# Row maxima sent from ScalarE's DMA queue, and small banks given to the user of the one left first

## Chip, cores and metric

The kernel runs on one core of a Trainium2 chip. The metric is device time in microseconds of one execution; the kernel before took 408.71 us in the median of three runs (405.86 to 409.57).

## What is computed

The reference is one transformer block with a modulation (adaLN) and a mixture of experts, over x of 4 x 512 x 128 in float32. Cut to what matters:

```
h = layernorm(x) * (1 + ca) + sa                 # the modulation comes from c
Q, K, V = h @ W_Q.T, h @ W_K.T, h @ W_V.T        # 16 heads of 8, rotary on Q and K
scores = Q @ K.T / sqrt(8), causal
attn = softmax(scores);  x = x + ga * (attn @ V) @ W_O.T
h = layernorm(x) * (1 + cb) + sb
x = x + gb * moe(h)                              # 8 experts, top 2, capacity 320, W1, gelu, W2
```

## The kernel before

The program is written by hand for five engines (TensorE PE, VectorE DVE, ScalarE ACT, GpSimd POOL, SyncE SP), each with its own stream of instructions; semaphores order them. One list, SCHEDULE (function schedule, line 78), sets the order of the attention's work. Every engine walks through this list and issues the items that concern it, so an engine that waits at one item holds up all its later ones.

The attention goes by batch (4) and by group of four heads (4 per batch): 16 groups, numbered 0 to 15. Q and K are split into three bf16 pieces, which are stored to DRAM (line 372) and loaded back (line 377) as stacks of 48 rows for each half of the heads, so that one matmul over 48 rows gives a product in higher precision. For each group the work is:

- **p1**: scores with queries on the partitions, in five units (matmuls of lines 666 and 674, out of stack_q and stack_k). DVE takes the row maxima from each unit (lines 1082 and 1086).
- **neg, mtr**: DVE writes the negated maxima as two bf16 pieces (lines 1097 and 1100). TensorE transposes them into a small PSUM bank (line 745). ScalarE copies them to neg_t (line 941). SyncE then sends them with two small transfers into two further rows of stack_q for each half (line 434), and each raises mrow_ld.
- **p2**: the scores once more, with keys on the partitions, over 50 rows. The two further rows subtract the maximum of each query. The first unit of p2 waits for mrow_ld. ScalarE takes the exponential of each unit (line 929).
- **pv, ot**: TensorE multiplies the exponentials by V (line 773) into a small bank, over four steps. ScalarE copies the result to o_t (line 935), which frees that bank.

The p1 units of group g + 1 run between the p2 units of group g. Scores use three pairs of PSUM banks in turn. All else (projections, transposes, the pv sums, output projection, router, ranks) shares the last two banks, the small banks: MISCB = 2, ps_misc, handed out ahead of time by misc_banks (lines 152 to 165). A user waits until the user before it in its bank has been read (semaphores misc_free0 and misc_free1; use_misc, line 643). While a pv sum is being built its bank is held and all others take the other one. In the kernel before the banks otherwise alternate.

SyncE's stream also holds the stores of the pieces, the stack loads, and later the loads of weights. Beside the first groups GpSimd sends fills of two DRAM buffers (slot_dram and back_dram, line 589), from its own DMA queue. Behind the attention follow the experts (lines 827 to 873), which the change does not touch.

Of the kernel before, what the change touches and what calls it, by code (L numbers as in the profile page):

```python
# [15 lines left out]
P = 128  # L16
# [5 lines left out]
NT = S // P  # L22
# [10 lines left out]
NG = H // GH  # L33
# [118 lines left out]
def misc_banks():  # L152


    bank, turn, uses, held, last = {}, {}, [0] * MISCB, None, 0
    for it in SCHEDULE:
        if it[0] in IN_MISC or it[0] == "pv" and it[2] == 0:
            last = 1 - last if held is None else 1 - held
            bank[it], turn[it] = last, uses[last]
            uses[last] += 1  # L160
            if it[0] == "pv":
                held = last
        elif it[0] == "ot":
            held = None
    return bank, turn


# [12 lines left out]
def block_kernel(nc, x, wq, wk, wv, wo, wr, w1, b1, w2, b2, c, wmod, cos, sin, out):  # L180
    with ExitStack() as ctx:
# [180 lines left out]
        def freed(key):  # L362
            return misc_free[MISC_BANK[key]]

        def reads(key):
            return MISC_TURN[key] + 1
# [19 lines left out]
        @block.sync  # L386
        def _(sp):
            sp.dma_start(c_sb[:, :], c).then_inc(c_ld, 16)
            sp.dma_start(x_sb[:, 0:NT, :], x[0].rearrange("(n p) d -> p n d", p=P)).then_inc(x_ld[0], 16)
            for i, w in enumerate((wq, wk, wv, wo)):  # L390
                sp.dma_start(w_raw[:, i, :], w).then_inc(w_ld, 16)
            sp.dma_start(wmod_sb[:, :], wmod).then_inc(wmod_ld, 16)
            sp.dma_start(cos_sb[:, :], cos).then_inc(table_ld, 16)
            sp.dma_start(sin_sb[:, :], sin).then_inc(table_ld, 16)
            sp.dma_start(x_sb[:, NT:2 * NT, :], x[1].rearrange("(n p) d -> p n d", p=P)).then_inc(x_ld[1], 16)

            for it in SCHEDULE:
                if it[0] == "store" and it[1] + it[2]:

                    b, side, i = it[1:]  # L400
                    sp.wait_ge((high_done, mid_done, piece_done)[i][side], b + 1)
                    store_piece(sp, b, side, i)
                elif it[0] == "store":
                    continue
                elif it[0] == "stack":

                    b, side = it[1:]
                    sp.wait_ge(piece_st[side], STORES * (b + 1))
                    if b >= 2:
                        sp.wait_ge(s2_full, UNITS * NG * (b - 1))  # L410
                    if b:
                        load_stack(sp, b, side, 0, SLOTS_H, stack_ld[b])
                    else:
                        load_stack(sp, 0, side, 0, PAIR, head_ld)
                    if (b, side) == (0, 0):
                        sp.wait_ge(half_done, 3)
                        sp.dma_start(halves[ROWT:P, :], halves[0:ROWT, :]).then_inc(half_ld, 16)
                    if (b, side) == (0, 1):
                        for i in range(2):
                            load_stack(sp, 0, i, PAIR, SLOTS_H, stack_ld[0])  # L420
                        sp.wait_ge(ones_done, 1)
                        for i in range(2):
                            for a in range(HALVES):
                                row = a * ROWT + KROWS
                                sp.dma_start(stack_k[i][row:row + MPIECES, :, :].rearrange("r h (n s) -> r (h n) s", s=P),
                                             ones_b[0:MPIECES, :].unsqueeze(1).broadcast_to([MPIECES, SLOTS_H * NT, P])
                                             ).then_inc(ones_ld, 16)
                elif it[0] == "mtr":
                    g = it[1]
                    b, s0, n = g // NG, (g % NG) * PAIR, MPIECES * PAIR * NT  # L430
                    sp.wait_ge(freed(it), reads(it))
                    for a in range(HALVES):
                        row = a * ROWT + KROWS
                        sp.dma_start(stack_q[b % 2][row:row + MPIECES, s0:s0 + PAIR, :]
                                     .rearrange("r h (n s) -> r (h n) s", s=P), neg_t[g % 2][a * n:(a + 1) * n, :]
                                     ).then_inc(mrow_ld[g % 4], 16)
                elif it == ("load",):
                    for b in range(2, B):
                        sp.dma_start(x_sb[:, b * NT:(b + 1) * NT, :],
                                     x[b].rearrange("(n p) d -> p n d", p=P)).then_inc(x_ld[b], 16)  # L440
                    sp.dma_start(b1_raw, b1.rearrange("e (f p) -> (e f) p", p=P)).then_inc(bias_ld, 16)
                    sp.dma_start(wr_sb[:, :], wr).then_inc(bias_ld, 16)

            def load_slots(e):
                sp.dma_start(xs[e % 2], slot_dram[e * SLOTS:(e + 1) * SLOTS, :].rearrange("(b p) r -> p b r", p=P)
                             ).then_inc(xs_ld[e % 2], 16)

            def load_w1(e):
                sp.dma_start(w1_sb[e % 2], w1[e]).then_inc(w1_ld[e % 2], 16)

            def load_w2(e):
                sp.dma_start(w2_sb[e % 2], w2[e].rearrange("(f p) d -> p f d", p=P)).then_inc(w2_ld[e % 2], 16)

            for i in range(2):
                sp.wait_ge(piece_done[i], B)
            for e in range(2):
                load_w1(e)
                load_w2(e)
            sp.wait_ge(s2_full, UNITS * NG * (B - 1))
            sp.dma_start(b2_bc, b2.rearrange("(o e) d -> o (e d)", o=1).broadcast_to([P, E * D])).then_inc(b2_ld, 16)  # L460

            for i in range(2):
                sp.wait_ge(sent[i], 16 * NT * TOPK * B // 2)
            sp.wait_ge(pv_done, GROUPS)
            load_slots(0)
            load_slots(1)
            for e in range(E):
                if e + 2 < E:
                    sp.wait_ge(xt_full, e + 1)
                    sp.wait_ge(dst_done, e + 1)  # L470
                    load_slots(e + 2)
                    sp.wait_ge(w1_done, e + 1)
                    load_w1(e + 2)
                if e >= 1 and e + 1 < E:
                    sp.wait_ge(y_full, 2 * e)
                    load_w2(e + 1)
            for i in range(2):
                sp.wait_ge(returned[i], 16 * SB * E // 2)
            for b in range(B):
                for k in range(TOPK):  # L480
                    sp.dma_start(back[b][:, k], back_dram[k * T + b * S:k * T + (b + 1) * S, :]
                                 .rearrange("(n p) d -> p n d", p=P)).then_inc(back_ld[b][k], 16)
            for b in range(B):
                if b % 2:
                    sp.wait_ge(mix_d, b // 2 + 1)
                else:
                    sp.wait_ge(mix_p, b // 2 + 1)
                sp.dma_start(out[b].rearrange("(n p) d -> p n d", p=P), x_sb[:, b * NT:(b + 1) * NT, :]
                             ).then_inc(out_st, 16)
            sp.wait_ge(out_st, 16 * B)  # L490
# [386 lines left out]
        def _(act):  # L877
# [7 lines left out]
            for it in SCHEDULE:  # L885
# [50 lines left out]
                elif kind == "mtr":  # L936
                    g = it[1]
                    m = full(it)[0:MPIECES * GH * NT, 0:P]
                    if g >= 2:
                        act.wait_ge(mrow_ld[(g - 2) % 4], 16 * HALVES * ((g - 2) // 4 + 1))  # L940
                    nc.scalar.copy(neg_t[g % 2][:, :], m).then_inc(freed(it), 1)
                elif kind == "ontr":
                    if it[1]:
                        act.wait_ge(misc_full, MISC["logit", it[1] - 1, 0, NT] + 1)
                    cols = slice(it[2] * P, it[3] * P)
                    nc.scalar.copy(on_t[:, cols], full(it)[:, cols]).then_inc(freed(it), 1)
                elif kind == "h2tr":
                    cols = slice(it[2] * P, it[3] * P)
                    nc.scalar.copy(h2_t[:, cols], full(it)[:, cols]).then_inc(freed(it), 1)
                elif kind == "gap":  # L950
                    b, lo, hi = it[1:]
                    act.wait_ge(gap_done, NT * b + hi)
                    nc.scalar.activation(gap_e[:, b, lo:hi], gap[:, b, lo:hi], ACT.Exp).then_inc(gape_done, hi - lo)
# [326 lines left out]
```

## Time and profile before

| | |
|---|---|
| median of three runs | 408.71 us (405.86 to 409.57) |
| profiled execution | 409.21 us, span 407.5 us, mean granted clock 0.821 |
| TensorE busy | 270.1 us, 66% of the span |
| VectorE busy | 232.7 us, 57% |
| GpSimd busy | 156.5 us, 38% |
| ScalarE busy | 144.1 us, 35% |
| chain that ended last, by engine | PE 44%, DVE 20%, DMA 11%, issue 9%, ACT 6% |
| transfer of the row maxima in that chain | 5% of the span |

The profile is of one execution. Busy time counts instructions on an engine; DMA issues and waits are not in it. The chain that ended last is followed back from the last instruction: at each step to what released it. The attention's groups run from about 50 to 273 us of the span, the experts from about 290 us to the end. A granted clock of 1.00 means TensorE's full 2.4 GHz, 0.50 means 1.2 GHz.

### The profile page before, as it was taken

What the parts mean: (1) busy time and instruction counts of PE and PEld (TensorE: products, weight loads), DVE (VectorE), ACT (ScalarE), POOL (GpSimd) and SP (SyncE); (2) the same over time, 40 slices, a digit from 0 to 9 for tenths busy, and PEclk for the clock granted to TensorE, in tenths of its full rate; (3) what the DMA queues carried; (4) which work ended last, traced back from release to release, by engine and by line L of the source; (5) the groups of instructions that cost most, each with busy time, mean ns of one, the idle gap of its engine ahead of it and who ended that gap; (6) DMA issues with size and microseconds to landing.
All of it is one profiled execution on the core that took longest, in us unless ns stands there. A gap on an engine that the chain in (4) does not pass through costs nothing.

```text
span 407.5 us, 6737 instructions
## 1 busy us (share of the span) xinstructions
PE 270.1 (66%) x2526; PEld 165.3 (41%) x2526; DVE 232.7 (57%) x576; ACT 144.1 (35%) x209; POOL 156.5 (38%) x191
## 2 busy tenths in 40 slices
PE   3343655079878585968988798976218999999300
PEld 2112222033333242342444344434107999999200
DVE  4589894036655466557868587427644554441045
ACT  2110133035273254273556455651105443333040
POOL 5351572000380015263322162266720366557622
PEclk9997858558886888686999699898558999999855
DMA  5078149910057800038600010150134243312182
GB/s 168 0 211 165 28 124 295 207 16 2 1 155 175 105 2 1 2 91 164 113 2 3 2 56 1 30 164 19 35 87 118 74 141 120 115 50 66 38 231 79
DMA packets 38336, 35.19 MB, mean 86 GB/s; under 512 B 4251, under 2 KB 34564, under 8 KB 38304
## 3 DMA queue, kind: packets, MB, share of 16 engines
q1 hardware_dynamic: 33856, 24.91, 25.6%
q0 software_dynamic: 3584, 9.07, 7.5%
q10 hardware_dynamic: 864, 0.79, 0.7%
q8 instruction: 20, 0.33, 0.3%
q14 instruction: 12, 0.10, 0.1%
HBM read 18.06 MB, written 16.92 MB: 86 GB/s over the span
## 4 chain that ended last, share of the span: by engine, by line
PE 44%; DVE 20%; DMA 11%; issue 9%; ACT 6%; POOL 5%; SPq 4%; ACTq 0%; POOLq 0%; DVEq 0%
PE ps L773 9%; PE ps L860 8%; PE ps L666 7%; PE ps L846 6%; DMA stack_q<-neg_t 5%; DVE mx L1086 5%; PE ps L674 3%; PE ps L717 3%; DMA piece_k<-piece 3%; SPq L372 2%; ACT probs L964 2%; DVE probs L1243 1%; DVE xhat L1001 1%; POOL rstd L554 1%; ACT o_t L935 1%
## 5 line engine op out<-in xcount | busy, mean ns | idle before, releaser
L929 ACT ACTIVATE probs<-ps 128x1024 f32<-128x1024 f32 x80 | 81.8, 1027 | 98.2 <-PE ps L674 76.7
L1086 DVE TENSOR_REDUCE mx<-ps 128x2 f32<-128x768 f32 (+1 forms) x96 | 79.4, 863 | 25.5 <-PE ps L674 25.2
L628 POOL DMA_INDIRECT back_dram<-probs,dst x40 | 42.0, 1051 | 45.7 <-DVE probs L1221 36.0
L666 PE MATMUL ps<-stack_q,stack_k 50*128 50x512 bf16 (+3 forms) x256 | 35.8, 342 | 32.1 <-DMA stack_q<-neg_t 22.7
L773 PE MATMUL ps<-probs,v_sb 128*32 128x256 f32 (+3 forms) x512 | 55.1, 512 | 0.7 <-ACT probs L929 0.7
L674 PE MATMUL ps<-halves 64*128 64x128 bf16 (+2 forms) x640 | 54.9, 254 | 0.0
L620 POOL DMA_INDIRECT slot_dram<-h,slot x32 | 32.1, 1003 | 38.5 <-DVE slot L1177 29.9
L674 PEld LDWEIGHTS ps<-halves 64*128 64x128 bf16 x640 | 32.9, 108 | 17.8 <-issue 7.0
L964 ACT ACTIVATE probs<-ps,b_t 128x640 f32<-128x640 f32 x32 | 25.2, 795 | 40.2 <-PE ps L846 39.3
L860 PE MATMUL ps<-rope_s,probs 128*128 128x128 f32 x320 | 37.1, 275 | 0.2 <-ACT probs L964 0.2
L860 PEld LDWEIGHTS ps<-rope_s,probs 128*128 128x128 f32 x320 | 36.6, 192 | 0.4 <-ACT probs L964 0.4
L666 PE MATMUL ps<-stack_k,stack_q 48*128 48x512 bf16 (+3 forms) x256 | 36.1, 346 | 0.3 <-DMA stack_k<-piece_k 0.3
L666 PEld LDWEIGHTS ps<-stack_q,stack_k 50*128 50x128 bf16 x256 | 9.7, 99 | 61.0 <-DMA stack_q<-neg_t 26.4
L1221 DVE TENSOR_TENSOR probs<-ps,stack_k 128x384 f32<-128x384 f32 (+1 forms) x16 | 7.9, 491 | 35.9 <-PE ps L860 35.9
L1082 DVE TENSOR_REDUCE mx<-ps 128x4 f32<-128x1024 f32 x16 | 19.5, 1220 | 14.3 <-PE ps L674 14.3
L553 POOL TENSOR_SCALAR vpe<-mv 128x4 f32<-128x4 f32 (+1 forms) x11 | 2.5, 224 | 58.4 <-DVE mv L996 58.4
L846 PE MATMUL ps<-xs_hi,w_hi 128*128 128x320 f32 x64 | 21.8, 340 | 1.8 <-ACT probs L964 1.5
L846 PE MATMUL ps<-xs_lo,w_hi 128*128 128x320 f32 x64 | 20.2, 316 | 0.0
L846 PE MATMUL ps<-xs_hi,w_lo 128*128 128x320 f32 x64 | 20.1, 315 | 0.0
L666 PEld LDWEIGHTS ps<-stack_k,stack_q 48*128 48x128 bf16 x256 | 10.5, 102 | 23.5 <-issue 16.2
L595 POOL TENSOR_TENSOR x_sb<-ao,x_sb 128x512 f32<-128x512 f32 x3 | 3.8, 1263 | 41.7 <-DVE ao L1118 41.7
L563 POOL TENSOR_TENSOR rope_s<-rope_s,sin_sb 128x512 f32<-128x512 f32 x7 | 8.9, 1266 | 28.2 <-DVE rope_c L1058 24.0
(158 smaller groups left out, 421.1 us busy)
## 6 DMA issues: line engine op xcount, KB each, us to landing
piece_k<-piece SPq DMA_DIRECT2D x24, 128.0 KB, 2.4
slot_dram<-empty POOLq DMA_DIRECT2D x4, 660.0 KB, 8.4
probs<-slot_dram SPq DMA_DIRECT2D x8, 330.0 KB, 3.7
piece_q<-piece SPq DMA_DIRECT2D x18, 128.0 KB, 2.4
stack_q<-piece_q SPq DMA_DIRECT2D x6, 384.0 KB, 10.0
stack_k<-piece_k SPq DMA_DIRECT2D x6, 384.0 KB, 11.5
back_dram<-empty POOLq DMA_DIRECT2D x4, 512.0 KB, 9.9
rope_c<-in_L_ffn_W SPq DMA_DIRECT2D x8, 256.0 KB, 4.0
```

Source lines behind the costliest of these rows:

```text
L620: pool.indirect_dma_start(slot_dram[:, :], bass.IndirectOffsetOnAxis(ap=slot[:, b, i, k:k + 1], axis=0), h2[b % 2][:, i, :], None, bounds_ ...
L628: pool.indirect_dma_start(back_dram[:, :], bass.IndirectOffsetOnAxis(ap=dst[:, e, n:n + 1], axis=0), y_sb[e % 2][:, n, :], None, bounds_ch ...
L666: nc.tensor.matmul(to[:, a, col:col + tiles * P], left, right, start=n == 0, stop=False, skip_group_check=True)
L674: last = nc.tensor.matmul(diagonals, select[r, :], mask[r, 0:n, at:at + hi - lo], start=False, stop=select is bottom, skip_group_check=True)
L717: nc.tensor.matmul(to, w_t[:, side, :], h_t[:, :], start=True, stop=True).then_inc(misc_full, 1)
L773: last = nc.tensor.matmul(ps_o[VW * j:VW * (j + 1), kc * P:S], v_sb[b % 2][:, kc, h, :], probs[:, g % 2, u, a, col:col + w], start=(kc == ...
L846: last = nc.tensor.matmul(ps_hid[n % 2][:, a, :], w[e % 2][:, f * P:(f + 1) * P], x[e % 2][:, a * HALF:(a + 1) * HALF], start=(i == 0), st ...
L860: last = nc.tensor.matmul(ps_y[i][:, n - tiles[0], :], hid[e % 2][:, f, n * P:(n + 1) * P], w2_sb[e % 2][:, f, :], start=(f == 0), stop=(f ...
L929: nc.scalar.activation(probs[:, g % 2, u, :, :], pair(it), ACT.Exp, scale=SCALE).then_inc(exp_done, 1)
L964: nc.scalar.activation(hid[e % 2][:, f, :].rearrange("p (a s) -> p a s", a=2), ps_hid[n % 2], ACT.Gelu, bias=b1_t[:, n:n + 1]).then_inc(hi ...
L1082: last = nc.vector.tensor_reduce(mx[g % 2][:, :, :, w // P - 1], to.rearrange("p a (j k) -> p a j k", k=w), AX.X, ALU.max)
L1086: last = nc.vector.tensor_reduce(mx[g % 2][:, :, j, tiles - 1], to[:, :, col:col + tiles * P], AX.X, ALU.max)
```

## The change

There are two edits. First, the pair of transfers of a group's row maxima is issued by ScalarE, right behind its copy to neg_t, in place of SyncE. ScalarE waits for its own copy (the bank's misc_free) before it issues. Second, misc_banks gives a user the bank that was left first: of the two banks, unless one is held, the one whose last use stands further back in the list. The end of a pv sum (ot) counts as a use of its bank. 18 users get another predecessor by this: the row-maxima transposes of groups 2, 3, 4, 7, 8, 11, 14 and 15, the pv sums of groups 1, 3, 10, 13 and 15, htr of batches 2 and 3, h2tr of batch 0, logit of batch 2, and the first otr of batch 3. Seven of the transposes (all of these but group 8's) and the h2tr stood behind an o_t copy before, and stand behind an earlier user now.

```diff
@@ -152,16 +152,18 @@
 def misc_banks():
 
 
-    bank, turn, uses, held, last = {}, {}, [0] * MISCB, None, 0
-    for it in SCHEDULE:
+
+    bank, turn, uses, held, left = {}, {}, [0] * MISCB, None, [-1] * MISCB
+    for n, it in enumerate(SCHEDULE):
         if it[0] in IN_MISC or it[0] == "pv" and it[2] == 0:
-            last = 1 - last if held is None else 1 - held
-            bank[it], turn[it] = last, uses[last]
-            uses[last] += 1
+            at = min((i for i in range(MISCB) if i != held), key=lambda i: left[i])
+            bank[it], turn[it] = at, uses[at]
+            uses[at] += 1
+            left[at] = n
             if it[0] == "pv":
-                held = last
+                held = at
         elif it[0] == "ot":
-            held = None
+            left[held], held = n, None
     return bank, turn
 
 
@@ -425,15 +427,6 @@
                                 sp.dma_start(stack_k[i][row:row + MPIECES, :, :].rearrange("r h (n s) -> r (h n) s", s=P),
                                              ones_b[0:MPIECES, :].unsqueeze(1).broadcast_to([MPIECES, SLOTS_H * NT, P])
                                              ).then_inc(ones_ld, 16)
-                elif it[0] == "mtr":
-                    g = it[1]
-                    b, s0, n = g // NG, (g % NG) * PAIR, MPIECES * PAIR * NT
-                    sp.wait_ge(freed(it), reads(it))
-                    for a in range(HALVES):
-                        row = a * ROWT + KROWS
-                        sp.dma_start(stack_q[b % 2][row:row + MPIECES, s0:s0 + PAIR, :]
-                                     .rearrange("r h (n s) -> r (h n) s", s=P), neg_t[g % 2][a * n:(a + 1) * n, :]
-                                     ).then_inc(mrow_ld[g % 4], 16)
                 elif it == ("load",):
                     for b in range(2, B):
                         sp.dma_start(x_sb[:, b * NT:(b + 1) * NT, :],
@@ -939,6 +932,13 @@
                     if g >= 2:
                         act.wait_ge(mrow_ld[(g - 2) % 4], 16 * HALVES * ((g - 2) // 4 + 1))
                     nc.scalar.copy(neg_t[g % 2][:, :], m).then_inc(freed(it), 1)
+                    act.wait_ge(freed(it), reads(it))
+                    b, s0, n = g // NG, (g % NG) * PAIR, MPIECES * PAIR * NT
+                    for a in range(HALVES):
+                        row = a * ROWT + KROWS
+                        act.dma_start(stack_q[b % 2][row:row + MPIECES, s0:s0 + PAIR, :]
+                                      .rearrange("r h (n s) -> r (h n) s", s=P), neg_t[g % 2][a * n:(a + 1) * n, :]
+                                      ).then_inc(mrow_ld[g % 4], 16)
                 elif kind == "ontr":
                     if it[1]:
                         act.wait_ge(misc_full, MISC["logit", it[1] - 1, 0, NT] + 1)
```

On ScalarE, around the row maxima of groups 0 and 1 (neg_t holds the transposed maxima, ps is PSUM, probs the exponentials, misc_free is raised when a small bank has been read). Before:

```order
L941 CAST neg_t<-ps 32x128 [waits misc_full]
L907 CAST piece<-rope_s 128x512 [waits rest_done0]
L907 CAST piece<-rope_s 128x512 [waits rest_done1]
L929 ACTIVATE probs<-ps 128x1024 [waits s2_full] x3
L941 CAST neg_t<-ps 32x128 [waits misc_full]
L929 ACTIVATE probs<-ps 128x1024 [waits s2_full] x2
```

Now:

```order
L934 CAST neg_t<-ps 32x128 [waits misc_full]
L939 DMA stack_q<-neg_t 2x8x128 [waits misc_free0]
L939 DMA stack_q<-neg_t 2x8x128
L900 CAST piece<-rope_s 128x512 [waits rest_done0]
L900 CAST piece<-rope_s 128x512 [waits rest_done1]
L922 ACTIVATE probs<-ps 128x1024 [waits s2_full] x3
L934 CAST neg_t<-ps 32x128 [waits misc_full]
L939 DMA stack_q<-neg_t 2x8x128 [waits misc_free1]
L939 DMA stack_q<-neg_t 2x8x128
L922 ACTIVATE probs<-ps 128x1024 [waits s2_full] x2
```

Two DMA issues, the first with a wait for ScalarE's own copy, stand between the copy and what comes next: in group 0 the second pieces of the next batch's Q and K, in group 1 the exponentials of group 0.

On SyncE, from the stack loads of batch 1 to the stores of batch 2's first pieces. Before:

```order
L377 DMA stack_q<-piece_q 48x8x512 [waits piece_st0]
L377 DMA stack_q<-piece_q 48x8x512
L377 DMA stack_k<-piece_k 48x8x512 [waits piece_st1]
L377 DMA stack_k<-piece_k 48x8x512
L434 DMA stack_q<-neg_t 2x8x128 [waits misc_free0]
L434 DMA stack_q<-neg_t 2x8x128
L434 DMA stack_q<-neg_t 2x8x128 [waits misc_free1]
L434 DMA stack_q<-neg_t 2x8x128
L434 DMA stack_q<-neg_t 2x8x128 [waits misc_free0]
L434 DMA stack_q<-neg_t 2x8x128
L372 DMA piece_q<-piece 16x8x512 [waits high_done0]
L372 DMA piece_q<-piece 16x8x512 x2
```

Now:

```order
L379 DMA stack_q<-piece_q 48x8x512 [waits piece_st0]
L379 DMA stack_q<-piece_q 48x8x512
L379 DMA stack_k<-piece_k 48x8x512 [waits piece_st1]
L379 DMA stack_k<-piece_k 48x8x512
L374 DMA piece_q<-piece 16x8x512 [waits high_done0]
L374 DMA piece_q<-piece 16x8x512 x2
L374 DMA piece_k<-piece 16x8x512 [waits high_done1]
```

The row maxima of groups 1, 2 and 3 stood behind the stack loads of batch 1, which wait for the stores of the pieces to land (piece_st). Now SyncE goes from the stack loads straight to the next batch's stores.

On TensorE, the transpose of group 3's row maxima and htr of batch 2 after it, with p1 and p2 units around them. Before:

```order
L674 MATMUL ps<-halves 128x2x64 x2
L674 MATMUL ps<-halves 128x2x128 x2
L745 MATMUL ps<-ident_b,neg_p 32x128 [waits neg_done,misc_free0]
L666 MATMUL ps<-stack_k,stack_q 128x384 [waits exp_done]
L666 MATMUL ps<-stack_k,stack_q 128x384
L666 MATMUL ps<-stack_k,stack_q 128x128 x2
L674 MATMUL ps<-halves 128x256 x2
L674 MATMUL ps<-halves 128x2x64 x2
L710 MATMUL ps<-ident,xhat 128x128 [waits xhat_done,misc_free1]
L710 MATMUL ps<-ident,xhat 128x128 x3
```

Now:

```order
L667 MATMUL ps<-halves 128x2x64 x2
L667 MATMUL ps<-halves 128x2x128 x2
L738 MATMUL ps<-ident_b,neg_p 32x128 [waits neg_done,misc_free1]
L659 MATMUL ps<-stack_k,stack_q 128x384 [waits exp_done]
L659 MATMUL ps<-stack_k,stack_q 128x384
L659 MATMUL ps<-stack_k,stack_q 128x128 x2
L667 MATMUL ps<-halves 128x256 x2
L667 MATMUL ps<-halves 128x2x64 x2
L703 MATMUL ps<-ident,xhat 128x128 [waits xhat_done,misc_free0]
L703 MATMUL ps<-ident,xhat 128x128 x3
```

The order is the same; the banks of the two are exchanged. The bank behind misc_free0 before was last used by the pv sum of group 1, which ScalarE's o_t copy frees. Now the transpose takes the bank that was last used by V of batch 1, and htr, which comes later, the one of the pv sum.

## Rows read from the trace of the kernel before

**Rows 1.** The page, first line: span and instructions.

```profile
span 407.5 us, 6737 instructions
```

**Rows 2.** Waits of TensorE: waiter, line <- releaser: us, times, longest.

```profile
PE ps L666 <- DMA stack_q<-neg_t: 22.7, 4, 16.9
...
PE ps L745 <- ACT o_t L935: 6.5, 9, 2.0
...
PE ps L801 <- ACT o_t L935: 2.8, 1, 2.8
...
PE ps L773 <- ACT probs L929: 0.7, 1, 0.7
```

**Rows 3.** Timeline, TensorE: start, us, line, op, count [idle before <-releaser].

```profile
66.29 0.85 PE L773 MATMUL ps<-probs,v_sb 128*32 128x384 f32 x8
84.05 0.61 PE L666 MATMUL ps<-stack_q,stack_k 50*128 50x512 bf16 x2 [16.91 <-DMA stack_q<-neg_t]
...
112.41 0.39 PE L666 MATMUL ps<-stack_k,stack_q 48*128 48x512 bf16 x2
...
124.67 0.61 PE L666 MATMUL ps<-stack_q,stack_k 50*128 50x512 bf16 x2 [0.53 <-DMA stack_q<-neg_t]
...
141.42 0.61 PE L666 MATMUL ps<-stack_q,stack_k 50*128 50x512 bf16 x2 [4.68 <-DMA stack_q<-neg_t]
```

**Rows 4.** Chain of waits, 55-90 and 114-143 us: start, us, what.

```profile
59.95 10.85 DMA piece_k<-piece
...
72.78 0.99 SPq L434
...
73.81 10.20 DMA stack_q<-neg_t
...
120.45 1.60 SPq L372
...
122.80 1.82 DMA stack_q<-neg_t
...
131.79 9.58 DMA stack_q<-neg_t
```

**Rows 5.** Timeline, ScalarE, around copies of row maxima.

```profile
62.81 0.24 ACT L941 CAST neg_t<-ps 32x128 bf16<-32x128 f32 x1
...
91.58 1.02 ACT L929 ACTIVATE probs<-ps 128x1024 f32<-128x1024 f32 x1 [0.94 <-PE ps L674]
...
117.69 0.24 ACT L941 CAST neg_t<-ps 32x128 bf16<-32x128 f32 x1
...
217.62 1.02 ACT L929 ACTIVATE probs<-ps 128x1024 f32<-128x1024 f32 x1 [0.60 <-PE ps L674]
```

**Rows 6.** Lines 434 and 372: ns min/median/max, first and last start.

```profile
L434 SPq DMA_DIRECT2D stack_q<-neg_t x32: 610/611/986, 55.3 to 261.9; - x32
...
L372 ACTq DMA_DIRECT2D piece_q<-piece x6: 525/614/808, 19.3 to 23.3; - x6
```

**Rows 7.** DMA queues, 60.5-63 us: packets, MB, share of 16 engines.

```profile
q0 software_dynamic: 126, 0.52, 83.5%
q1 hardware_dynamic: 130, 0.13, 19.3%
```

**Rows 8.** DMA packets, 55 to 58 us.

```profile
DMA packets 41, 0.01 MB, mean 4 GB/s; under 512 B 36, under 2 KB 41, under 8 KB 41
```

**Rows 9.** Waits of SyncE's queue: us, times, longest.

```profile
SPq L434 <- ACT neg_t L941: 119.7, 13, 16.2
```

**Rows 10.** Windows: length, busy PE PEld DVE ACT POOL (count), granted clock, DMA, GB/s.

```profile
84.10:89.00 4.90, 4.90 (x49) 2.10 (x49) 1.82 (x4) 1.93 (x2) 0.00 (x0) 0.50 0.01 3
89.00:94.80 5.80, 5.54 (x49) 2.20 (x47) 3.49 (x5) 3.69 (x6) 0.00 (x0) 0.52 0.01 1
...
141.40:147.00 5.60, 5.58 (x53) 2.36 (x53) 2.49 (x3) 2.79 (x4) 0.00 (x0) 0.61 0.00 0
```

**Rows 11.** DMA issues, 18-26.4 us: KB each, median us to landing.

```profile
piece_q<-piece ACTq DMA_DIRECT2D x6, 128.0 KB, 2.8
```

## The prediction, written before the changed kernel ran

> **What bounds the kernel now.** I read the page first, for the span of 407.5 us [rows 1], then the waits of TensorE, then the chain of waits around the longest of them. TensorE's longest kind of wait is for the transfer of the row maxima into stack_q: 22.7 us in four waits. It also waits for ScalarE's copy of o_t, which frees a small bank: 6.5 us before the transposes of the row maxima, 2.8 us once before h2tr [rows 2]. The reader should see that the 22.7 us are two stalls and little else. In group 1 TensorE's last work before the p2 scores starts at 66.29 and runs 0.85, to 67.14; the scores start at 84.05, after 16.91 idle. In group 5 they start at 141.42 after 4.68 idle. Group 4 adds 0.53 [rows 3].
>
> The chain of waits says why [rows 4]. In group 1 SyncE holds the row maxima back: it waits for a store of pieces, issued at 59.95, which takes 10.85 to land, then issues stack loads of batch 1, and only then, at 72.78, the row maxima. ScalarE had them ready at 62.81 + 0.24 = 63.05 [rows 5]. So 9.7 us go to the place in SyncE's program. The second transfer of the pair then takes 10.20, from its issue at 73.81 to 84.01. In group 4 the pair is late behind a store that was issued at 120.45, but its second transfer lands in 1.82. In group 5 the issue isn't late, and the landing takes 9.58. The two slow ones are the two that follow stack loads in SyncE's own queue; 1.82 us is the landing with none ahead.
>
> **The change part by part.**
>
> *Removed from SyncE: 32 issues*, of a median of 0.611 us each [rows 6]. Its stores and stack loads move up by little, and what they feed starts much later: batch 1's first p1 scores run at 112.41 [rows 3], after a stack that had landed before the row maxima behind it (84.01). I count nothing.
>
> *Group 1, issue.* ScalarE issues when its copy is done, at 63.05, and the second issue follows one issue later, at 63.05 + 0.611 = 63.7.
>
> *Group 1, landing.* At that time GpSimd's fills (q0) and SyncE's stores (q1) share the DMA engines: from 60.5 to 63 us they moved 126 and 130 packets, one for one, though the bytes were 0.52 and 0.13 MB [rows 7]. So a second queue is served packet for packet, not after the backlog of the first. A pair of row-maxima transfers has 36 small packets: all those under 512 B from 55 to 58 us, when group 0's pair ran [rows 8]. At 130 packets in 2.5 us, or 52 per us over 16 engines, 36 packets take 0.7 us if spread over all engines, and 5.5 us if the two rows that each transfer writes go through two engines (18 packets each, at 3.25 per us). The landing is then 1.82 + 0.7 = 2.5 to 1.82 + 5.5 = 7.3 us. I take the middle, 4.9: landed at 68.6, a stall of 1.5 in place of 16.9. **Gain 15.4**; the ends of this case are 13.0 and 16.9.
>
> Here a rule is weighed. The Trainium skill (DMA: Bandwidth & Descriptors, section "Queues, rings and completion order") says that each DMA engine takes turns between the queues that have work for it. The 126 to 130 packets agree.
>
> *Group 5.* The second issue stays at 131.79 [rows 4]; with 4.9 us it lands at 136.7, when TensorE's work before it is done (141.42 − 4.68 = 136.74). **Gain 4.7**; with 7.3 us it is 2.3.
>
> *Group 4.* The copy ends at 117.69 + 0.24 = 117.93 [rows 5], so the second issue comes at 118.5 in place of 122.80, and the 0.53 go: **gain 0.5**. *The other groups:* in 13 of 16 SyncE stands waiting for the copy [rows 9], so the issue is not late, and the landing lies under other work of TensorE. Nothing there.
>
> *Banks.* For seven transposes of row maxima and one h2tr the wait for o_t's copy gives way to a wait for an earlier user of the other bank. At most 6.5 + 2.8 = 9.3 us go [rows 2]; at least nothing, since what comes next on TensorE waits for DVE's maxima and ScalarE's exponentials, which don't move up with it, and what follows h2tr is a copy that stands behind the same o_t on ScalarE. I take a third, **gain 3**, as only the longest of these waits (2.0 and 2.8) leave room for more than one step of that chain.
>
> *Clock.* Behind the long stall, from 84.1 to 94.8, TensorE's granted clock was 0.50 and 0.52, and from 141.4 to 147, behind group 5's, 0.61 (1.00 is 2.4 GHz, 0.50 is 1.2). TensorE was busy 4.90, 5.54 and 5.58 us in these stretches [rows 10]. At 2.4 GHz all the way at most half of that would go, 8 us; at least nothing, if a remaining stall of 1.5 us brings the same fall. I take **3**: group 5's stretch alone, where no stall is left, is worth up to 2.8.
>
> *Added to ScalarE:* 16 waits for its own copy and 32 issues. ScalarE's six stores at the start took 0.525 to 0.808, median 0.614 [rows 6], so a pair holds it 1.23 us, 19.6 in all. Queued behind the pair are the exponentials, for which pv and the banks of the scores wait. After a copy of row maxima the next exponential started after an idle 0.94 us in group 2 and 0.60 in group 11 [rows 5]. A hold of 1.23 outlasts these by 0.29 and 0.63, so the cost is 0, where the idle time is longer, to 16 × 0.63 = 10.1. TensorE's pv waited for an exponential only once, 0.7 us [rows 2], so a small delay is mostly absorbed: **cost 2**.
>
> **Sum.** 15.4 + 4.7 + 0.5 + 3 + 3 − 2 = 24.6 us. The profiled execution took 409.2 (the span and 1.7 around it), so 384.6; the median of the runs is 0.5 lower, and I predict **384**. With low ends of landing, group 5, banks and clock and a cost of 4 (13.0 + 2.3 + 0.5 + 1 − 4 = 12.8) it is 396; with high ones (16.9 + 4.7 + 0.5 + 5 + 6 − 1 = 32.1) it is 376.6.
>
> **Rivals.** *The transfer lands no sooner.* The DMA engines are the same ones, and a small transfer took 10 us beside the bulk. Then only the late issue is won: 63.7 + 10.20 = 73.9 in place of 84.01, a gain of 10.1 in group 1, none in group 5, and some 2.5 for all the rest: 396. For it speaks that a store took 10.85 to land in this stretch; against it the one-for-one packets, and that a 128 KB store from ScalarE's queue landed in 2.8 us when SyncE's queue was busy too [rows 11]. Chance 0.17. The Trainium skill has a rule for this outcome (the same page, section "Issuing engines are not separate DMA queues"): another issuer saves only the time of issuing, as all DMAs run on the same 16 engines. The packets of rows 7 speak against it where a queue's own backlog is in front.
>
> *ScalarE becomes the bound, and it gets slower.* A store of SyncE's at 120.45 took 1.60 to issue under load [rows 4]. If each issue on ScalarE took that, a pair would hold it 3.2 us, 2.3 more than the 0.94 that it idles, and 16 × 2.3 = 36.8 on the path gives 409.2 − 26.6 + 36.8 = 419. It decides from a hold of 0.94 + 26.6 / 16 = 2.6 us per pair. Against it: ScalarE's longest issue so far is 0.808. Chance 0.04.
>
> *The gain is given back.* If group 4, the first of the next batch, waited for its stack or for DVE's chain until near its old time, only group 5 would stay: 404 to 405. But group 4's scores lie 28 us behind group 1's p2 (112.41 and 84.05). Chance 0.06.
>
> **How the numbers follow.** The forecast has 0.73. A range of 376 to 398 holds it and the first rival; outside stay the other two and an extreme of several terms at once. About 1% (4 us) is what runs of this kernel can tell from no change. Faster by more than that: 0.91; within it: 0.05; slower: 0.04.
>
> **What would show it.** Group 1's p2 scores start within 3 us of TensorE's work before them, and group 5's without a wait; if it is 7 us or more, the landing was the error. TensorE's waits for o_t shrink by 3 us or more, and its waits for DVE don't grow by as much. ScalarE's issues stand near 0.61 us; over 1.3 the cost was wrong. The granted clock in the 10 us behind group 1's p2 tells the clock term.

## The result, and the profile after

The change makes the kernel faster by 1.6%: the median of four runs is 401.19 us (400.91 to 404.03), beside 409.14 us (405.86 to 409.88) of the kernel before on the same chip. The ratio is 0.9845, with a 95% interval of 0.9806 to 0.9884. The forecast of 384 us was 17 us too low, and the time lies outside the range of 376 to 398. The nearest rival was "the transfer lands no sooner" (396). The chip runs some executions of a kernel slower than others: ratios here compare the faster ones alone, medians are of all, and the trace is of a slower one in *fills spread* and in *stack loads behind the row maxima*.

TensorE's waits in the kernel after read waiter, line <- releaser: us, times, longest. Line 659 is the scores (666 before), line 738 the transpose of the row maxima (745 before):

```profile
PE ps L703 <- DVE xhat L1001: 14.6, 4, 6.9
PE ps L659 <- DMA stack_q<-neg_t: 12.4, 3, 7.7
...
PE ps L659 <- DVE mx L1086: 10.1, 12, 3.0
...
PE ps L659 <- ACT probs L922: 3.8, 3, 1.8
...
PE ps L738 <- ACT o_t L928: 2.1, 3, 1.7
```

The wait for the row maxima fell from 22.7 us to 12.4 [rows 2], where the forecast left 1.5. The wait of the transposes for o_t fell from 6.5 to 2.1, and the 2.8 of h2tr is gone. A wait of the scores for exponentials, 0.3 before, is 3.8 now.

Where they lie is told by TensorE's timeline (start, us, line, op, count [idle before <-releaser]):

```profile
67.31 0.85 PE L766 MATMUL ps<-probs,v_sb 128*32 128x384 f32 x8
75.85 0.61 PE L659 MATMUL ps<-stack_q,stack_k 50*128 50x512 bf16 x2 [7.69 <-DMA stack_q<-neg_t]
...
109.37 0.39 PE L659 MATMUL ps<-stack_k,stack_q 48*128 48x384 bf16 x4 [1.68 <-ACT probs L922]
113.92 0.61 PE L659 MATMUL ps<-stack_k,stack_q 48*128 48x256 bf16 x4 [1.76 <-ACT probs L922]
...
130.99 0.61 PE L659 MATMUL ps<-stack_q,stack_k 50*128 50x512 bf16 x2 [3.87 <-DMA stack_q<-neg_t]
...
192.75 0.39 PE L659 MATMUL ps<-stack_q,stack_k 50*128 50x512 bf16 x2 [0.83 <-DMA stack_q<-neg_t]
```

Group 1's stall is 7.69 in place of 16.91 [rows 3], group 5's 3.87 in place of 4.68, group 4's 0.53 is gone, and group 9 has a new one of 0.83. The p2 scores of group 1 start at 75.85, 8.2 us earlier than before, and that is already the whole gain: the same start stands 8.5 us earlier in group 3, 8.5 in group 4, 10.4 in 5, 8.8 in 6, 8.1 in 9 and 8.5 in 15, and the span of 399.5 us is 8.0 shorter [rows 1].

The chain of waits of the kernel after, around groups 1 and 5 (start, us, what):

```profile
63.50 0.14 ACT neg_t L934
63.67 0.62 ACTq L939
64.32 11.49 DMA stack_q<-neg_t
...
121.43 0.62 ACTq L939
...
122.08 8.86 DMA stack_q<-neg_t
```

The issue comes nearly where the forecast put it: the first at 63.67 (forecast 63.05), the second at 64.32 (63.7). The landing doesn't: 11.49 and 8.86 us, where the forecast took 4.9 and allowed 7.3. Behind SyncE's own stack loads, before, they were 10.20 and 9.58 [rows 4].

Two windows of the DMA queues, 63.6 to 69.1 us and then 69.1 to 75 us, cut the landing of group 1 in two (packets, MB, share of 16 engines; q0 is GpSimd's queue, q1 SyncE's, q10 ScalarE's):

```profile
q0 software_dynamic: 364, 1.38, 85.3%
q1 hardware_dynamic: 198, 0.19, 14.9%
...
q0 software_dynamic: 355, 1.32, 83.5%
q1 hardware_dynamic: 361, 0.36, 21.7%
q10 hardware_dynamic: 36, 0.01, 0.7%
```

For 5.5 us after ScalarE's first issue not one packet of its queue ran, while fills, stores and stack loads moved 562. Then all 36 ran within 5 us, from 69.17 to 74.16 by the packets' own times. In group 0, with little in flight, the first packet came 1.4 us after the issue (55.39 and 56.78).

### The profile page after: what moved, and what is told of

It is laid out like the page before. It is cut to its first block, busy times and chain, and to the rows that moved or that the text cites. A ratio compares the mean times of both kernels' runs of the same rounds, so it can differ in the third digit from the quotient of the medians.

```text
span 399.5 us, 6737 instructions
## 1 busy us (share of the span) xinstructions
PE 272.8 (68%) x2526; PEld 168.6 (42%) x2526; DVE 234.0 (59%) x576; ACT 144.1 (36%) x209; POOL 156.9 (39%) x191
## 4 chain that ended last, share of the span: by engine, by line
PE 45%; DVE 22%; DMA 9%; issue 8%; ACT 7%; POOL 6%; ACTq 2%; SPq 0%; POOLq 0%; DVEq 0%
PE ps L766 9%; PE ps L853 8%; PE ps L659 7%; DMA stack_q<-neg_t 7%; PE ps L839 6%; DVE mx L1086 6%; PE ps L667 3%; PE ps L710 3%; ACT probs L922 2%; ACT probs L964 2%; DVE probs L1243 2%; DVE xhat L1001 1%; POOL rstd L547 1%; ACT o_t L928 1%; PE ps L787 1%
## 5 line engine op out<-in xcount | busy, mean ns | idle before, releaser
L659 PE MATMUL ps<-stack_q,stack_k 50*128 50x512 bf16 (+3 forms) x256 | 35.6, 341 | 23.3 <-DMA stack_q<-neg_t 12.4
```

The costliest lines, as they stand in the source:

```text
L659: nc.tensor.matmul(to[:, a, col:col + tiles * P], left, right, start=n == 0, stop=False, skip_group_check=True)
```

## The experiments

Two theories were held against each other. **Backlog:** a small transfer doesn't begin to run while bulk that was issued before it is in flight, whichever queue that bulk is in; what has to change is the order of issue. **Shared engines only:** the small packets take their turns with the bulk, and the bulk costs them a share. In the first four runs the first theory was held in a narrower form, "order of issue": what SyncE and ScalarE issue reaches the DMA engines in the order of issue. The wider form, bulk from whichever queue, was written after the run with the stack loads from GpSimd. Edits are against the kernel after unless a sentence says otherwise.

**Queue only, and banks only.** Each half of the change alone: the kernel after with the old misc_banks, and the kernel before with the new one.

> The changed kernel with the old rule for the small banks: only the row maxima moved to ScalarE's queue. If the banks are worth the 3 us forecast, this is 404 us; if the waits they removed came back elsewhere, it is 400 to 402, as with both edits. Both theories on the landing (order of issue, shared engines) expect group 1's p2 scores to wait 6 to 9 us here, as in the changed kernel.

> The kernel before with the new rule for the small banks alone. Worth 3 us as forecast: 406 us. Waits come back elsewhere: 408 to 410, with TensorE's waits for o_t down by about 7 us and its waits for DVE and the exponentials up by as much. Group 1 keeps its stall of 16 to 17 us either way.

Measured: queue only 402.15 us (399.32 to 404.08) beside 409.93, ratio 0.9821 (0.9738 to 0.9904). Banks only 407.44 (405.07 to 408.73), ratio 0.9933 (0.9896 to 0.9969). So the banks are worth 2.5 us alone, and the queue carries most of the rest; whether the banks add anything to the queue these intervals can't tell. Group 1's stall is 7.8 us with the queue only and 16.5 with the banks only, as expected. TensorE's waits with banks only show where the banks' gain ends:

```profile
PE ps L747 <- DVE neg_p L1102: 9.0, 3, 7.7
...
PE ps L668 <- ACT probs L931: 3.0, 3, 1.7
PE ps L747 <- ACT o_t L937: 2.1, 3, 1.7
```

Of the 6.5 us for o_t 4.4 are gone, but 1.3 come back as a wait for DVE's neg_p (7.7 before) and 2.7 as a wait for exponentials (0.3 before). This last wait is there with SyncE issuing, so ScalarE's issues don't cause it; with queue only it is 1.0.

**Fills spread.** Each of GpSimd's four fills waits for the row maxima of one group, so that they don't come in one burst.

```diff
                 elif it[0] == "fill":
+                    n = it[1] + 1
+                    pool.wait_ge(mrow_ld[n % 4], 16 * HALVES * (n // 4 + 1))
```

> The changed kernel with GpSimd's four fills each held until the row maxima of groups 1, 2, 3 and 4 have landed, so that none runs beside group 1's pair. Theory of the order of issue (what SyncE and ScalarE issue reaches the DMA engines in the order of issue, whichever queue): group 1's pair still stands behind SyncE's stack loads, issued just before it, lands 7 to 10 us after its second issue, and the stall stays 3 to 6 us; 395 to 398 us. Theory of the shared engines (queues take turns packet by packet, and the pair is slow because it takes turns with the large packets of the fills on few engines): without the fills it lands within 5 us, the stall is at most 1 us; 392 to 395 us. Group 5 keeps its stall of about 4 us by both.

Measured: 409.02 us (403.41 to 410.76), ratio 0.9918 (0.9870 to 0.9965), where the kernel after has 0.9845: about half of the gain is lost. The gates stand in GpSimd's one stream and hold the rstd and rotary work behind them; TensorE then waits 8.20 us at 98.97 for xhat and 6.04 at 123.11 for exponentials. Both theories forecast 392 to 398, so the total decides nothing between them. The trace still tells something. Group 1's pair was issued at 63.65 with no fill in flight, only stores and stack loads in q1 (990 packets from 63.6 to 70); its first packet still came at 70.0, and the stall was 7.01, more than either theory gave (3 to 6, and at most 1). So the delay needs no fills. Group 5's stall was 2.23, forecast about 4.

**Stack loads from GpSimd.** GpSimd issues batch 2's four stack loads in place of SyncE.

> The changed kernel with batch 2's four stack loads issued by GpSimd in place of SyncE: the same bytes on the same DMA engines beside group 5's row maxima, but not issued by SyncE. Theory of the order of issue: group 5's pair lands 2 to 3 us after its second issue (as with nothing ahead), and the stall of 3.9 us before group 5's p2 scores goes to under 0.5. Theory of the shared engines: the landing stays 7 to 10 us and the stall 2 to 5 us. Group 1 is as in the changed kernel. One look, so the total says little: 397 to 402.

One run: 401.22 us. GpSimd issued the loads at 117.58 to 120.12, ScalarE its pair at 120.94. The first packet of the pair came at 128.46, and the stall was 3.93, as with the loads in SyncE's queue (3.87). The shared engines were expected to give 2 to 5 here, the narrower theory under 0.5, so this run goes against the narrower one. By 128.46 GpSimd's loads had all but drained: 308 of their packets ran from 121 us to then, and 20 after it. So the delay doesn't come from something that SyncE's and ScalarE's queues alone share.

**Stack loads behind the row maxima.** SyncE waits for the landing of the pair of groups 1, 5 and 9 before it issues the stack loads of the next batch.

```diff
                     if b >= 2:
                         sp.wait_ge(s2_full, UNITS * NG * (b - 1))
+                    if b:
+                        sp.wait_ge(mrow_ld[1], 16 * HALVES * b)
```

> The changed kernel, but SyncE issues the stack loads of batches 1, 2 and 3 only when the row maxima of groups 1, 5 and 9 have landed. Theory of the backlog (a small transfer starts late whenever a bulk transfer that was issued before it is still in flight, from whichever queue): group 5 has nothing ahead of its pair any more, which lands 2 to 3 us after its second issue, and its stall of 3.9 us goes, as does group 9's 0.8. In group 1 the fills stay ahead: its stall stays 4 to 8 us. 395 to 398 us. Theory of the shared engines (turns, on few engines): the same for groups 5 and 9, and in group 1 the stall falls to under 3 us, as one of two bulk queues is gone: 390 to 393 us.

Measured: 394.38 us (390.37 to 397.71), ratio 0.9613 (0.9554 to 0.9671). The time alone doesn't decide between the two forecasts (395 to 398, 390 to 393); the stalls do. TensorE's waits for the row maxima, from its timeline:

```profile
74.61 0.61 PE L661 MATMUL ps<-stack_q,stack_k 50*128 50x512 bf16 x2 [6.24 <-DMA stack_q<-neg_t]
...
87.97 0.39 PE L661 MATMUL ps<-stack_q,stack_k 50*128 50x512 bf16 x2 [1.91 <-DMA stack_q<-neg_t]
...
198.56 0.39 PE L661 MATMUL ps<-stack_q,stack_k 50*128 50x512 bf16 x2 [1.56 <-DMA stack_q<-neg_t]
```

Groups 5 and 9 have no stall left. Group 1 keeps 6.24, with the fills and the last stores in front: issue at 63.72, first packet at 69.47, last at 73.23. By a share of the engines it should have been under 3. New are 1.91 in group 2, beside which the stack loads now run, and 1.56 in group 10, which now meets the stack loads and the weights behind them.

**Half of the stack loads behind.** Only K's half waits; Q's half is issued as in the kernel after.

> The changed kernel, but of the stack loads of batches 1 to 3 only the half for K waits for the landing of the row maxima of groups 1, 5 and 9; the half for Q is issued ahead of them as before. So half the bytes stand ahead of group 5's pair. By the backlog its packets start when that half has drained: 3 to 5 us after the first issue in place of 7.9, and the stall of 3.9 us in group 5 goes to 0 to 1. If the start is late by a fixed time as soon as any bulk is in flight, they start 6 to 8 us after the issue and the stall stays over 2 us.

One run: 393.85 us. In group 5 the loads of Q were issued at 118.24 and drained by about 124.5. The pair, issued at 122.27, sent its 36 packets between 123 and 125, and the scores start at 127.89 with no wait. With half the bulk in front the packets come earlier: the first at 123.93, 1.66 us after the first issue, sooner than the backlog theory had it (3 to 5) and far from a fixed delay (6 to 8). Group 1, with the fills and Q's half in front, still waits 7.40.

**All bulk behind, from either queue.** The stack loads wait as above, and the first fill waits for the pair of group 2. *All on ScalarE* is this. In *all on SyncE* the row maxima are sent by SyncE, as before the change, and the stack loads stand one group later in the list, which the second piece of the diff shows.

```diff
                 elif it[0] == "fill":
+                    if it[1] == 0:
+                        pool.wait_ge(mrow_ld[2], 16 * HALVES)
...
-        put(g, 41, ("stack", b, 0), ("stack", b, 1))
+        put(g + 1, 27, ("stack", b, 0), ("stack", b, 1))
```

> As the kernel with the stack loads behind the landing, and GpSimd's first fill waits until the row maxima of group 2 have landed, so that no bulk transfer is in flight at the pairs of groups 1, 5 and 9. By the backlog: the stalls of 7.7, 3.9 and 0.8 us of the changed kernel go: 401.2 less 12.4, so 387 to 391 us. If ScalarE's issues cost more than the landing, group 1 would still start late: 395 or more.

> The same order of the bulk (stack loads after the landing, fills after group 2's pair, new rule for the banks), but the row maxima in SyncE's queue, as in the kernel before; the stack loads' place in the list is moved behind the transpose of group 1, 5 and 9 for that. If the order was all that mattered, and ScalarE's queue is worth nothing by itself, this equals the kernel above within 1.5 us; as ScalarE is freed of 20 us of issues, it may be 2 to 4 us faster: 384 to 390. If the queue of its own is what counts, it is 4 us or more slower.

Measured: 388.14 us (387.64 to 389.23), ratio 0.9500 (0.9466 to 0.9534), on ScalarE; 388.26 (385.54 to 388.82), ratio 0.9489 (0.9458 to 0.9521), on SyncE. On ScalarE, the DMA window from 63.7 to 65.9 us holds group 1's pair and nothing else:

```profile
DMA packets 36, 0.01 MB, mean 4 GB/s; under 512 B 36, under 2 KB 36, under 8 KB 36
...
q10 hardware_dynamic: 36, 0.01, 1.7%
```

The issue is at 63.71, the first packet at 64.98, the last at 65.77. TensorE's timeline has the scores right behind its other work, with no idle time:

```profile
67.64 0.85 PE L770 MATMUL ps<-probs,v_sb 128*32 128x384 f32 x8
68.42 0.39 PE L663 MATMUL ps<-stack_q,stack_k 50*128 50x512 bf16 x2
```

On SyncE they start at 67.27, without a wait either. With the order of the bulk mended, the totals show no difference between the queues. The waits for row maxima that are left do differ: with ScalarE's queue 1.45 us in group 10, beside weights; with SyncE's 1.67 in group 2, beside the moved stack loads, and 1.87 in group 4, whose pair SyncE issues at 105.42, behind stores of pieces, and ScalarE at 102.91. Both versions wait 4.82 us for xhat at 87 us, where the kernel after waits 2.71: the gated fills stand ahead of batch 2's rstd in GpSimd's stream.

**Fills placed later in the list.** To take that wait away, the fills' gate goes, and the first three fills move behind that rstd.

```diff
-        put(2 + i, 0, ("fill", i))
+        put(4 + i // 3, 2 - 2 * (i // 3), ("fill", i))
```

> All_act with the gate of the fills taken away and the fills placed further back in the list instead: the first three stand behind the rstd of batch 2 in GpSimd's stream (before, they stood ahead of it), so that they start at about 83 us and rstd is not held behind them. If the wait of 4.82 us for xhat at 87.22 came from rstd standing behind the gate and six issues of fills, it shrinks by about 2.5 (DVE waited 2.56 for rstd) and the time is 385 to 387. If the fills, now 5 us later, are in flight when group 3's row maxima are sent, the backlog theory wants a first packet 5 us or more after the issue and a wait of TensorE in group 3; then 388 or more.

> The same placement of the fills with the row maxima in SyncE's queue. If that queue costs nothing once the bulk transfers stand behind the row maxima, this is within 1% of all_act_list; 385 to 387 too.

Measured: 385.23 us (383.99 to 385.57), ratio 0.9415 (0.9358 to 0.9472), on ScalarE; 384.26 (382.91 to 387.14), ratio 0.9411 (0.9339 to 0.9483), on SyncE. These are the fastest versions, and again the totals show no difference between the queues; group 10 still waits 2.17 with ScalarE's, groups 2 and 4 1.11 and 1.49 with SyncE's. TensorE's timeline, with ScalarE's queue, shows the wait for xhat shortened by 2.0, where 2.5 was expected:

```profile
85.18 1.09 PE L705 MATMUL ps<-ident,xhat 128*128 128x128 f32 x4 [2.83 <-DVE xhat L1003]
```

The feared wait in group 3 didn't come. Its pair was issued at 83.28, 0.4 us ahead of the first fill (83.70), and all its 36 packets ran before 86.

## Why the prediction was wrong, point by point

**Group 1, landing: the step that failed.** The working took 1.82 us as the fixed part of a landing and added turns of the packets, 0.7 to 5.5 us. The range for the turns held: 36 packets took 5.0 us, near the end at which each transfer goes through two engines, though the sum took the middle. The fixed part didn't hold. The 11.49 us are 4.85 until the first packet (64.32 to 69.17), 4.99 of packets, and 1.65 to the scores' release. With no bulk in flight, in group 1 of *all on ScalarE*, the first two are 0.61 and 0.79. So some 4.2 of the 6.6 us by which the landing passed the forecast's 4.9 are the late start. The one-for-one packets of [rows 7] were taken to mean that a newcomer is served at once; they show how two queues that are running share the engines. So the scores started at 75.85, not at 68.6: the gain was 8.2 in place of 15.4. The rule on turns that was weighed there, of the Trainium skill (DMA: Bandwidth & Descriptors, section "Queues, rings and completion order"), agrees with the packets once they run, about one per 0.28 us on each engine if there are two; the error was to draw a start time from it.

**Group 5.** The same step. The pair was sent 0.7 us behind four stack loads, and its first packet came at 129.32, when these had all but drained. The gain was 0.8, forecast 4.7.

**The rival "lands no sooner".** Its mechanism held: 11.49 and 8.86 stand against 10.20 and 9.58. It came out at 396 and not at 401 because group 1's landing was even longer than that, and because the 2.5 us that it left for all the rest came to nothing. I gave it 0.17, as I held a store that landed in 2.8 us [rows 11] against one that took 10.85 [rows 4]; the second was the nearer row, for it ran beside the same fills. The rule of the Trainium skill that stood with it (DMA: Bandwidth & Descriptors, section "Issuing engines are not separate DMA queues") agrees with the pairs of runs: 388.14 and 388.26, 385.23 and 384.26.

**SyncE's work that moves up, "I count nothing".** This step left something out. SyncE no longer stands 119.7 us in waits for the copies [rows 9], and in its list the loads of expert weights come next. In SyncE's timeline before they start at

```profile
262.63 0.36 SPq L449 DMA_DIRECT2D rope_c<-in_L_ffn_W  x1
```

and after, 84 us earlier, at

```profile
178.55 0.42 SPq L442 DMA_DIRECT2D rope_c<-in_L_ffn_W  x1
```

Group 9's pair is issued at 186.22, and its first packet comes at 190.95, when the stack loads have drained (by about 188 us) and the weights' packets run (186 to 194.5); group 9 waits 0.83. No run shows that the weights are needed for a stall of this size: with banks only, where they start at 261.33 as before, group 9 waits 0.88 behind stack loads alone.

**ScalarE's hold.** Most pairs took 1.28 us, as expected, but those of groups 0, 1 and 4 took 1.90, 1.93 and 2.29; one issue took 1.62, above the 1.3 that the prediction named. ScalarE's timeline:

```profile
63.67 1.93 ACTq L939 DMA_DIRECT2D stack_q<-neg_t  x2
65.64 1.94 ACT L922 ACTIVATE probs<-ps 128x1024 f32<-128x1024 f32 x2 [2.00 <-issue]
...
109.47 2.29 ACTq L939 DMA_DIRECT2D stack_q<-neg_t  x2
```

The last two lie beside long issues of SyncE's: two of 2.25 us in all from 63.42, three of 5.08 from 108.81. In group 1 the exponentials are late by this, and TensorE's work before the scores ends at 68.16 in place of 67.14, but the landing hides it. What is seen of a price is 0.8 us in the waits for exponentials (3.8, against 3.0 with banks only); forecast was 2.

**Banks.** 2.5 us alone, forecast 3. What comes behind a freed bank limits it, as said, and it is exponentials more than DVE.

**Group 4.** The 0.53 went, as forecast, but with luck. The forecast had its pair issued early and landing as before; in fact its first packet came 4.4 us after the first issue (109.47 and 113.84), beside stores and fills, and its last at 114.85. The scores start at 116.21, so this late start lay under other work.

**Clock.** Forecast 3, and nothing is left of it at the end. It was to come from a group 5 without a stall, and a stall of 3.87 was left there. The 11 us behind the scores of groups 1 and 5 after (window: length, busy PE PEld DVE ACT POOL with counts, granted clock, DMA share, GB/s):

```profile
75.90:86.70 10.80, 10.60 (x106) 5.29 (x106) 6.16 (x9) 5.51 (x7) 0.00 (x0) 0.67 0.63 144
131.00:141.90 10.90, 10.68 (x89) 6.04 (x91) 4.75 (x7) 5.05 (x7) 1.27 (x1) 0.54 0.01 2
```

and the same two stretches before:

```profile
84.10:94.90 10.80, 10.54 (x93) 4.39 (x95) 5.31 (x8) 5.62 (x7) 0.00 (x0) 0.51 0.01 2
141.40:152.30 10.90, 9.82 (x107) 4.98 (x109) 6.30 (x12) 6.09 (x8) 1.26 (x1) 0.80 0.01 2
```

Behind group 1 the granted clock rose from 0.51 to 0.67. Behind group 5, where a stall stayed, it fell from 0.80 to 0.54, and the way from group 5's p2 to group 6's took 14.6 us in place of 12.9. Why it is lower there, behind a shorter stall, these runs don't settle.

**The sum, with what was measured:** 8.2 for group 1, 0.8 for group 5, 0.5 for group 4, 2.5 for the banks, less 0.8 for group 9, 0.8 for exponentials and 1.7 behind group 5, gives 8.7; the span fell by 8.0. The 2.5 is from runs of another pair of kernels, so the sum is a rough one. The missing 16 us are the landing's (7.2 + 3.9), the clock's (3 + 1.7) and small terms.

**What stays open.** The runs show that a start is delayed by bulk issued earlier, be it GpSimd's fills, SyncE's loads or the same loads from GpSimd, and that issuing ahead of the bulk avoids it. They don't show where between issue and first packet the transfer waits. Nor is it simply the end of the bulk: in group 5 the pair ran when the stack loads had all but drained, in group 1 it ran from 69 to 74 while the fills ran on to 79 and the stack loads to 84. And not all bulk delays: group 8's pair was issued at 169.28, among SyncE's stores of pieces (326 packets of its queue from 169.2 to 170.7 us), and its first packet came after 1.40 us. So the backlog theory as worded above is too strong; the delays lie beside fills and loads.

## What to carry to other kernels

A small transfer on which the longest path waits is to be issued ahead of the bulk, not from another queue beside it: here the order together with the new banks was worth 5 to 6% with either queue, the banks alone 0.7%, and the queue alone 1.8%. Bulk that is moved meets other small transfers, so look at these too: groups 2 and 10 came to wait 1.9 and 1.6 us. Equal packet counts of two queues tell how running transfers share the engines, not when a new one starts; for that, look for a small transfer that was issued into the same traffic. And when an engine loses its waits, follow its list to the next DMA it will issue, and ask what that will meet.

## What the runs showed of the hardware that was not expected

In the kernel after, the first packet of a pair of 4 KB transfers came 4.4 to 7.9 us after the first issue in the four groups beside fills, stack loads or loads of weights (1, 4, 5 and 9), and 1.3 to 1.5 us after it in the other twelve, one of them (group 8) among stores. A pair issued 0.4 us ahead of the first of three fills was through in under 3 us (83.28 to 85.42). An issue on ScalarE, 0.62 us as a rule, took up to 1.62 while SyncE's were long too.
